# Last batch of a transformer layer with experts: more PSUM banks, transposes inside a product, and expert outputs added by DMA

## The edit

In the last batch, the eight column blocks of the first layer go to banks 5, 7, 0, 2 and 1, 3, 0, 2, and the waits that kept a bank from being written before its gelu had read it fall away there. The transposes of the last batch's second half are placed between column blocks 1 and 2 of the first half's second layer. In the last batch the subtraction for half 0 is done before the statistics of half 1. The expert outputs of batches 3, 4 and 5 are no longer loaded and added by VectorE: six DMAs issued by GpSimd add them to `x_all`, the first output of the three batches and then, for each, the second output. They wait until the outputs of batch 2 are loaded and both halves of batch 5 have their residual sum. SyncE stores batches 3 to 5 when the second of their DMAs has landed, ahead of the stores of batches 1 and 2 and of the load of batch 7's expert outputs. VectorE adds batch 6 in the place of 3 and 4, and batch 7 in the place of 5, 6 and 7.

```diff
-        ADD_FIRST, ADD_PROJ, ADD_NORM, ADD_REST = (0,), (1, 2), (3, 4), (5, 6, 7)
+        ADD_FIRST, ADD_PROJ, ADD_NORM, ADD_REST = (0,), (1, 2), (6,), (7,)
+        SUMS = ADD_FIRST + ADD_PROJ + ADD_NORM + ADD_REST
+        BY_DMA = (3, 4, 5)
         UP_BANKS = ((5, 7, 6, 7), (6, 7, 6, 7))
+        LAST_BANKS = ((5, 7, 0, 2), (1, 3, 0, 2))
...
+        def up_bank(b, h, f):
+            return (LAST_BANKS if b == LAST else UP_BANKS)[h][f]
...
# SyncE
-            for b in range(MID + 1):
+            for b in ADD_FIRST + ADD_PROJ:
                 for k in range(2):
                     load_y(k, b)
             def store(b):
-                sp.wait_ge(s("sum_done"), b + 1)
+                if b in BY_DMA:
+                    sp.wait_ge(y_in[1][b], 16)
+                else:
+                    sp.wait_ge(s("sum_done"), SUMS.index(b) + 1)
...
-            for y in ADD_PROJ:
+            for y in BY_DMA + ADD_PROJ:
                 store(y)
             sp.wait_ge(s("x1_ready"), NG)
             for k in range(2):
                 load_y(k, LAST)
-            for y in ADD_NORM + ADD_REST[:-1]:
+            for y in ADD_NORM:
                 store(y)
...
# GpSimd
+            for k in range(2):
+                pool.wait_ge(y_in[k][ADD_PROJ[-1]], 16)
+            pool.wait_ge(s("res_done"), 2 * MID + 2)
+            for k in range(2):
+                for b in BY_DMA:
+                    if k == 1:
+                        pool.wait_ge(y_in[0][b], 16)
+                    g.dma_start(x_all[:, b * TPB:(b + 1) * TPB, :], ye_v[k, :, b], accum_op=ALU.add)\
+                        .then_inc(y_in[k][b], 16)
...
# ScalarE, gelus
-                    a.activation(hh[:, f, :], banks[:, UP_BANKS[h][f], :], ACT.Gelu,
+                    a.activation(hh[:, f, :], banks[:, up_bank(b, h, f), :], ACT.Gelu,
...
# VectorE
-            def after_attention(b, h):
+            def after_attention(b, h, between=lambda: None):
...
                 v.tensor_tensor(x1[:, h], ..., ALU.add).then_inc(s("x1_ready"), 1)
+                between()
                 dve.wait_ge(s("x1_ready"), gi + 1)
...
-                    after_attention(b, h)
-                    if h == 1:
-                        split_b(b, 0)
+                    after_attention(b, h, (lambda: split_b(b, 0)) if h == 1 else (lambda: None))
...
# TensorE, trans_b
-                free_wait(pe, s("gelu_done"), 2 * b * NF + (NF - 1 if (b, h) == (LAST, 1) else 0))
+                free_wait(pe, s("gelu_done"), 2 * b * NF)
...
# TensorE, ff_up
-                        free_wait(pe, s("gelu_done"), gi * NF + f - 1)
+                        if b != LAST:
+                            free_wait(pe, s("gelu_done"), gi * NF + f - 1)
...
-                        last = mm(banks[:, UP_BANKS[h][f], :], ...)
+                        last = mm(banks[:, up_bank(b, h, f), :], ...)
...
# TensorE, ff_down
-            def ff_down(b, h):
+            def ff_down(b, h, fs=range(NF)):
...
-                for f in range(NF):
+                for f in fs:
...
# TensorE, pe_step
-                if ff:
+                if b == LAST:
+                    ff_down(b, 0, range(NF // 2))
+                    trans_b(b, 1)
+                    ff_down(b, 0, range(NF // 2, NF))
+                elif ff:
                     ff_down(b, 0)
...
-                if b == LAST:
-                    trans_b(b, 1)
```

More of the change, by code:

```diff
@@ L1098, in dve_step @@
                     add_ys(ADD_REST)
-                    dve.wait_ge(s("sum_done"), NBATCH)
+                    dve.wait_ge(s("sum_done"), len(SUMS))
                 if ff:
@@ L1325, in ff_up @@
                             pe.wait_ge(s("bT_split"), gi + 1)
-                        last = mm(banks[:, UP_BANKS[h][f], :], w1_p[:, w_, f * P:(f + 1) * P], bT_p[:, h, x_, :],
+                        last = mm(banks[:, up_bank(b, h, f), :], w1_p[:, w_, f * P:(f + 1) * P], bT_p[:, h, x_, :],
                                   start=(i == 0), stop=(i == 2))
                     last.then_inc(s("w1_done"), 1)
-            def ff_down(b, h):
+            def ff_down(b, h, fs=range(NF)):
                 gi = 2 * b + h
@@ L1336, in ff_down @@
                 bank = down_bank(b, h)
-                mm(banks[:, bank, :], ones_b[:, 0:P], bias_2[:, :, :].rearrange("p c n -> p (c n)"),
-                   start=True, stop=False)
-                for f in range(NF):
+                if 0 in fs:
+                    mm(banks[:, bank, :], ones_b[:, 0:P], bias_2[:, :, :].rearrange("p c n -> p (c n)"),
+                       start=True, stop=False)
+                for f in fs:
                     pe.wait_ge(s("gelu_done"), gi * NF + f + 1)
@@ L1343, in ff_down @@
                                   start=False, stop=(f == NF - 1 and t == GT - 1))
-                last.then_inc(s("w2_done"), 1)
+                if NF - 1 in fs:
+                    last.then_inc(s("w2_done"), 1)
             def pe_step(b, ff, att, proj):
```

## The computation

```python
x = L0_attn_src                       # (8, 1024, 128) f32
xn = _layernorm(x)
x = x + attn_ref(xn, ...) + ffn_ref(xn, ...)

def attn_ref(src, ...):
    x = src + linear_attention(layer_norm(src, g1, be1))     # 16 heads of 8
    h = gelu(layer_norm(x, g2, be2) @ w1 + b1)               # 128 -> 512
    return x + h @ w2 + b2                                   # 512 -> 128

def ffn_ref(x, ...):                  # top 2 of 8 experts
    weights, sel = top_k(x @ gate_w, 2); weights = softmax(weights)
    y = expert_e(x)                   # 128 -> 512, gated, -> 128, for each expert
    return sum_k y[sel_k] * weights_k
```

## The kernel as it stood

| | us |
|---|---|
| median of 3 runs | 514.07 (512.91 to 514.75) |
| profiled execution, its own time | 514.62 |
| its span | 512.2 |
| TensorE busy | 465.1 (91%) |
| VectorE busy | 398.1 (78%) |
| ScalarE busy | 333.6 (65%) |
| GpSimd busy | 333.9 (65%) |

### One profiled run, no edit

One profiled execution on the slowest core, in us unless ns is written; L12 is line 12 of the kernel. 1 busy time (PEld: TensorE's weight loads), 2 busy tenths in 40 slices (PEclk: granted clock), 3 DMA queues, 4 the chain that ended last, 5 costly groups with the idle time before them and its releaser, 6 DMA issues. The chain is left out here.

```text
span 512.2 us, 11765 instructions
## 1 busy us (share of the span) xinstructions
PE 465.1 (91%) x3592; PEld 425.8 (83%) x3592; DVE 398.1 (78%) x1009; ACT 333.6 (65%) x761; POOL 333.9 (65%) x329
## 2 busy tenths in 40 slices
PE   2689579899899999969999999999999999999985
PEld 2588468778788888959999999999998999887964
DVE  6989687886969886787777777878777777367997
ACT  2587948595756565667767776777777777447232
POOL 8698777777777777707787777877786778500000
PEclk9999799999999999979999999999999999999989
DMA  7500111111141121536768676868687775195234
GB/s 243 161 3 6 49 54 57 51 55 53 44 137 54 52 73 55 157 90 183 233 198 249 191 244 196 254 187 248 206 243 214 206 223 152 30 374 214 84 123 164
DMA packets 47191, 74.42 MB, mean 145 GB/s; under 512 B 9197, under 2 KB 29561, under 8 KB 47130
## 3 DMA queue, kind: packets, MB, share of 16 engines
q1 hardware_dynamic: 38490, 56.62, 36.3%
q0 software_dynamic: 8640, 17.06, 9.7%
HBM read 51.17 MB, written 23.39 MB: 146 GB/s over the span
## 5 line engine op out<-in xcount | busy, mean ns | idle before, releaser
L437 POOL DMA_INDIRECT expert_rows<-xn_rows,slot_u x128 | 127.4, 995 | 40.8 <-issue 38.7
L1474 PE MATMUL banks<-w_ring,hs 128*128 128x128 f32 x568 | 82.9, 282 | 0.5 <-DVE hs L1165 0.5
L1134 DVE TENSOR_TENSOR w_split<-ew_ring,w_split 128x512 fp32r<-128x512 f32 x71 | 49.2, 694 | 40.3 <-ACT w_split L617 40.2
L1474 PEld LDWEIGHTS banks<-w_ring,hs 128*128 128x128 f32 x568 | 75.4, 193 | 1.6 <-DVE hs L1165 0.7
L468 POOL DMA_INDIRECT expert_out<-bb,xg_first x48 | 55.7, 1160 | 31.9 <-ACT bb L658 14.7
L1460 PE MATMUL banks<-xT_p,w_split 128*128 128x256 f32 x426 | 71.6, 297 | 0.0
L1450 PE MATMUL banks<-xT_p,w_split 128*128 128x256 f32 x426 | 69.2, 299 | 2.2 <-DVE xT_p L1152 2.1
L468 POOL DMA_INDIRECT expert_out<-bb,ek x48 | 56.4, 1176 | 16.6 <-issue 12.5
L1326 PE MATMUL banks<-bT_p,w_p 128*128 128x512 f32 x192 | 54.9, 420 | 9.4 <-ACT hh L578 3.2
L468 POOL DMA_INDIRECT expert_out<-bb,x x46 | 52.8, 1147 | 14.1 <-issue 11.6
L1460 PEld LDWEIGHTS banks<-xT_p,w_split 128*128 128x128 f32 x426 | 61.7, 194 | 0.0
(11 more groups left out here) (216 smaller groups left out, 919.3 us busy)
## 6 DMA issues: line engine op xcount, KB each, us to landing
ew_ring<-in_ew SPq DMA_DIRECT2D x71, 256.0 KB
w_ring<-in_ew2g SPq DMA_DIRECT2D x71, 129.0 KB
x_all<-in_src SPq DMA_DIRECT2D x8, 512.0 KB, 4.4
aT_all<-expert_out SPq DMA_DIRECT2D x8, 512.0 KB, 8.3
xn_rows<-expert_out SPq DMA_DIRECT2D x8, 512.0 KB, 9.0
out<-x_all SPq DMA_DIRECT2D x7, 512.0 KB, 2.6
xg_first<-expert_rows SPq DMA_DIRECT2D x24, 132.0 KB
ek<-expert_rows SPq DMA_DIRECT2D x24, 132.0 KB
```

The costliest lines, as they stand in the source:

```text
L437: g.indirect_dma_start(xs, bass.IndirectOffsetOnAxis(ap=index, axis=0), src, None)\
L1134: v.tensor_tensor(w1_split[:, n % RS, 1, :], ew_ring[:, n % RW, :], w1_split[:, n % RS, 0, :], ALU.subtract).then_inc(s("w1_low"), 1)
L1474: mm(banks[:, 6 + n % 2, t * D:(t + 1) * D], hs[:, n % 2, c * MT + t * P:c * MT + (t + 1) * P], w2_ring[:, u, c * D:(c + 1) * D], start=(c ...
```

## Measured

Run time went down by 0.91%.

| | before | after |
|---|---|---|
| median, us | 514.07 (512.91 to 514.75) | 509.38 (508.16 to 510.41) |
| span of the profiled execution, us | 512.2 | 506.2 |
| TensorE, VectorE, GpSimd busy, us | 465.1, 398.1, 333.9 | 461.1, 391.4, 339.7 |

The ratio is 0.9909 with a 95% interval of 0.9885 to 0.9934: 4.7 us faster.

A forecast was written before the change was run, and what follows sets the result against it. The last 24 us were taken as bound by the last batch's feed-forward and, at the very end, VectorE. The final addition moves from 509.64 to near 505.4: 4.2 us, taken as 4.0, giving 510.1 us, range 508.5 to 512.3.

The forecast's parts named there:

- That TensorE would set the end after the change: Final stretch: four expert additions, about 4.9 us, leave VectorE, so the tail becomes TensorE's; final addition near 505.4 instead of 509.64.
- Transfers that add, as the risk: Six adding DMAs ahead of batch 7's load: over 6.5 us each loses everything; 9 us each gives about 528 us.
- how TensorE's gain was divided: Last batch: second half's first layer starts near 497.6 instead of 500.06 and loses a 0.25 us wait; 2.7 us in all.
- copy and subtraction would hide under half of a product: Second half's transposes start near 495, not 498.05; about 1.3 us behind them hides under the product's remaining 1.8 us.
- while VectorE would wait: Two of batch 6's expert additions, 1.22 us each, are done earlier, in time VectorE would spend waiting for TensorE.
- the first half's second layer would start 1.0 us earlier: Last batch: subtraction 0.87 us earlier and about 0.15 us less waiting start this layer near 493.1 us.
- The earlier subtraction: Last batch, first half: its low part is subtracted before the statistics, 0.87 us earlier, which TensorE gains.
- Separate banks: Last batch's first layer: waits on the activation vanish, about 0.15 us in the first half, 0.25 us in the second.
- The clock, named as the spread: Granted 0.62 in 490 to 494.5 us, six products 2.90 us; a shorter gap may avoid it, a shifted one cost about 1.3 us.

## Looking back

### Why the prediction was right

The forecast was 510.1 us, faster, within 508.5 to 512.3; 509.38 us was measured (514.07 before). It summed the gain to 4.2 us and took 4.0; 4.7 us were measured.

- **The main cause.** Before, two bounds ended about 1 us apart. VectorE had ten expert additions of 1.22 us, of which the last six stood between the last subtraction and the end, and ended them at 508.32 us; TensorE ended the last batch's feed-forward at 507.39 us. The whole gain needs both moved. Counted from the residual addition of batch 6's second half (the mark) to the end of the span, it took 25.05 us before and 20.13 after, 4.92 less. With TensorE's part of the change alone, and all expert outputs added by VectorE again, it was 0.43 us less (24.62 us), and the kernel's time was that of before (ratio 0.9996). With the additions by DMA alone it was 2.96 us less (22.09 us), and the kernel was 0.44% faster (ratio 0.9956). Together: 0.91%.
- **That TensorE would set the end after the change: right.** The last residual addition waits 2.55 us for TensorE, and in the kernel before it followed the expert additions without a wait.
- **Transfers that add, as the risk: it didn't come.** Six additions of 512 KB took 20.5 us in all, 3.4 us each, against the 6.5 us that would have lost everything; the load of batch 7's expert outputs behind them started where it did before, 1.32 us behind the mark. The stretch between the residual additions of batches 5 and 6, in which they ran, took 26.83 us against 26.85.
- **The step that failed: how TensorE's gain was divided.** The prediction had the second half's first layer start 2.5 us earlier, mostly because copy and subtraction would hide under half of a product. It started 2.83 us earlier (10.08 us behind the mark against 12.91), but not for that reason. With the transposes put back behind the whole product the tail was 20.16 us, 0.03 more. What sets this start after the change is VectorE: norm, then the two expert additions of batch 6, which end 9.4 us behind the mark; TensorE waits 0.55 us twice. The prediction let those additions run "while VectorE would wait", and did not lay them beside the subtraction that follows them in VectorE's order.
- **That the sum came near all the same is in part luck.** By the prediction the first half's second layer would start 1.0 us earlier; it started 2.6 us earlier (4.36 us behind the mark against 6.97), because six products ran at the full clock again (1.26 us) and the bank's wait cost 0.5 and not 0.15 us. The sum was 1.6 us too small there; TensorE's two waits for VectorE, left out too, took back 1.1 of them. The end of the last product moved by 3.3 us, where 2.7 was forecast.
- **The earlier subtraction, priced at 0.87 us: absorbed in the same way.** Put back alone, the tail was 20.1 us. Put back together with the transposes it was 21.09. Each of the two suffices to bring TensorE's side under VectorE's wall, so each alone looks worthless, and the pair is worth 0.96 us.
- **Separate banks, priced at 0.15 us in the first half and 0.25 in the second: too small.** With the old banks alone put back the tail was 0.45 us longer, all of it from the second half, whose wait, listed with 0.24 us, cost 0.51 on TensorE. In the first half the 0.48 us that they save were taken up by TensorE's wait for VectorE. Two kernels that differ only by the banks, both without the earlier subtraction and the moved transposes, show both halves: 0.49 us and 0.48 us, and tails of 22.09 and 21.09 us. With the pair's 0.96 us that makes up the 1.96 us between the DMA additions alone and the whole change.
- **The clock, named as the spread: it moved TensorE, and hardly the end.** The trace before had six products at 2.90 us under a granted clock of 0.62; they took 1.64 us where the clock stayed at 1.00. But VectorE set the end before. What TensorE's low clock and its longer chain cost there together is at most the 0.44 us by which VectorE's last subtraction started later than with TensorE's changes and the full clock. So the gain of the whole change isn't one of the clock; of the 2.96 us for the DMA additions alone, about 1.3 are (an estimate from the same six products, 2.90 against 1.64 us). Whether the clock falls more seldom in the changed kernel can't be said from one trace of each.

### What to carry to other kernels

When two engines end within a microsecond or two of each other, shortening one gives at most the distance to the other: here TensorE's edits alone gave 0.43 us, and 4.92 together with VectorE's. Lay both chains from one mark to the end, and price a change by the later of the two afterwards, not by the chain it shortens. Then look for the next wall: after a chain is shortened, its waits for the other engine's program order (here, two additions queued ahead of a subtraction) say how much was really needed, and parts that look worthless one by one may be reserves for each other. Compare stages of single traces from a common mark: the kernel before alone took 512.3 to 517.3 us in 30 executions, a spread as large as the whole gain.

### What the runs showed of the hardware

- **DMA that adds into SBUF moved about half as many bytes.** With the DMA engines' share at 1.01, 189 GB/s were counted in 12 us of the additions; plain loads of the same tensor in the same sizes moved 350 GB/s at 1.03: a factor of 0.54. The additions went through GpSimd's queue and the plain loads through SyncE's, and no run sent a plain load through GpSimd's, so the queue's share in this is not shown. The Trainium skill, "Collectives: The Full Stack", section "The bandwidth ceiling: the fold count and why AG ≠ RS ≠ AR", says of reductions between cores that they run at half the rate not because the add costs cycles, but because it needs two source reads. The 0.54 agrees with that for a local addition; the reads aren't apart in the trace.
- **Two additions into the same bytes are made to wait by semaphore.** GpSimd issues each batch's second addition only when its first has landed (2.89, 1.66 and 2.43 us of waiting). The Trainium skill, "DMA: Bandwidth & Descriptors", section "Rules for kernel authors", says that an accumulating DMA reads its destination and writes it later with nothing holding the bytes in between. No run here left the wait out, so nothing here shows what would happen.
- **The same gap doesn't always bring the low clock.** In the kernel before TensorE was busy for 1.39 of 3.0 us, its longest idle stretch 0.84 us, and the granted clock was 0.62 in the next 4.5 us. In three other kernels, all with the subtraction behind the statistics, it was busy for 1.37, 1.36 and 1.35 of 3.0 us in the same place, and the clock stayed at 1.00. After a full idle stretch of 2.94 us, with VectorE doing all additions, twelve products took 4.29 us at a granted clock of 0.66, where 3.02 is what they take at the full clock.
- **A wait inside a stream of products costs more than it lists:** 0.24 us listed, 0.51 us in all. Three kernels with the wait took 3.36 or 3.37 us from the first product to the bias product, four without it 2.86 to 2.89.
